# Layer 3's routing and row scatter moved into its attention blocks, image by image

## The edit

Layer 3's normalization, expert choice, slots and row scatter are cut into four images. Those of image b-1 are called from inside the block of image b: on VectorE at row tiles 2, 3 and 6 (and the slots at row tile 0 of the block after), on ScalarE at tiles 4, 5 and 7, on TensorE at 4, 5 and 7. What concerns the last image, and the slots of the third, comes after attention. In both attentions VectorE keeps the splits of the first image alone; for the others ScalarE writes the first bfloat16 parts from PSUM beside the raw values, and GpSimd does the subtractions and copies. In layer 3 ScalarE alone copies the transposed weights out of PSUM. GpSimd's queue in layer 3 holds the splits, row parts and scatters in the order shown. `finish_route` is the tail of `route` of before (counts and tile indices).

```diff
+                def first_image_parts():
+
+                    cols = slice(0, L)
+                    dve.wait_ge(S["qk_raw"], f * RAWS + 1)
+                    nc.vector.tensor_copy(k_parts[:, 0, cols], k_raw[:, 0, :]).then_inc(S["k1_part"], 1)
+                    dve.wait_ge(S["k1_part"], f + 1)
+                    nc.vector.tensor_tensor(k_rest[:, 0, :], k_raw[:, 0, :], k_parts[:, 0, cols], ALU.subtract)
+                    nc.vector.tensor_copy(q_parts[0][:, cols], q_raw[:, 0, :]).then_inc(S["q1_part"], 1)
+                    dve.wait_ge(S["q1_part"], f + 1)
                     nc.vector.tensor_copy(q_parts[1][lo, cols], q_parts[0][lo, cols])
-                    nc.vector.tensor_tensor(q_rest[hi, h, :], q_raw[hi, h, :], q_parts[0][hi, cols], ALU.subtract).then_inc(S["qk_rest"], 1)
-
...
-                        dve.wait_ge(S["pT_ready"], n0 + i + 3)
-                        dve.wait_ge(S["av_ready"], n0 + i + 1)
-                        m = min((i + 1) * P, HALF) if f else HALF
-                        nc.vector.tensor_copy(PT[:, i % 2, 0:m], ps[:, 6, 0:m]).then_inc(S["ev_dve"], 1)
-                        if more and i == 1 and b:
-                            key_parts(b + 1)
-                        if more and i == 2:
-                            query_parts(b + 1)
-                        if more and i == 4:
-                            third_parts(b + 1)
+                        if not f:
+                            dve.wait_ge(S["pT_ready"], n0 + i + 3)
+                            dve.wait_ge(S["av_ready"], n0 + i + 1)
+                            nc.vector.tensor_copy(PT[:, i % 2, 0:HALF], ps[:, 6, :]).then_inc(S["ev_dve"], 1)
                         if i == 5:
                             aside(b)
+                        if f and b >= 2 and i == 0:
+                            slots_of(b - 2)
+                        if f and b and i == 2:
+                            centred(b - 1)
+                        if f and b and i == 3:
+                            normed(b - 1)
+                        if f and b and i == 6:
+                            choose(b - 1)
...
-                key_parts(0)
-                query_parts(0)
-                key_parts(1)
-                third_parts(0)
+                first_image_parts()
...
+            def centred(r):
+
+                t = slice(r * T, (r + 1) * T)
+                s, x = lnst_all[:, 0, t], xr_all[:, t, :]
+                link(nc.vector.tensor_reduce(s, x, AX.X, ALU.add))
+                link(nc.vector.scalar_tensor_tensor(cen_r[r], wide(s, C), -1.0 / C, x, ALU.mult, ALU.add))
+                link(nc.vector.tensor_tensor(tn_r[r], cen_r[r], cen_r[r], ALU.mult))
+                link(nc.vector.tensor_reduce(s, tn_r[r], AX.X, ALU.add))
+
+            def normed(r):
+
+                s, v, rs, tmp = (lnst_all[:, k, r * T:(r + 1) * T] for k in (0, 1, 2, 3))
+                link(nc.vector.tensor_scalar(v, s, 1.0 / C, 1e-5, ALU.mult, ALU.add))
+                rsqrt(dve, link, rs, v, tmp)
+                nc.vector.tensor_tensor(tn_r[r], cen_r[r], wide(rs, C), ALU.mult).then_inc(S["ln5_ready"], 1)
+
+            def choose(r):
+
+                tiles = slice(r * T, (r + 1) * T)
+                lg, top, topi, idxf = lg_all[:, tiles, :], top_all[:, tiles, :], topi_all[:, tiles, :], idxf_all[:, :, tiles]
+                dve.wait_ge(S["lg5_ready"], 1 + 2 * r + 1)
+                link(nc.vector.tensor_copy(lg.rearrange("p (h t) e -> p t h e", h=2), ps[:, 0, 0:EXP_TILES].rearrange("p (t h e) -> p t h e", h=2, e=E)))
...
+                for t in range(T):
+                    last = nc.vector.max(top[:, t, :], lg[:, t, :])
+                link(last)
+                apart()
+                for t in range(T):
+                    last = nc.vector.max_index(topi[:, t, :], top[:, t, :], lg[:, t, :])
+                link(last)
+                link(nc.vector.tensor_copy(idxf.rearrange("p k t -> p t k"), topi[:, :, 0:2]))
+                nc.vector.tensor_tensor(lg, lg, wide(top[:, :, 0], E), ALU.subtract).then_inc(S["lgd5_ready"], 1)
+                one = [gts_all[:, k, tiles] for k in range(2)]
...
+                    link(nc.vector.tensor_tensor(one[k], rows(iota8[:], T), wide(idxf[:, k, :], E), ALU.is_equal))
+                nc.vector.tensor_tensor(by_t(chosen_b[:, r * EXP_TILES:(r + 1) * EXP_TILES]), one[0], one[1], ALU.add).then_inc(S["routed"], 1)
+
+            def slots_of(r):
+
+                tiles = slice(r * T, (r + 1) * T)
+                one = [gts_all[:, k, tiles] for k in range(2)]
+                lg, scratch8 = lg_all[:, tiles, :], gate_all[:, tiles, :]
+                w0, s, e1 = (lnst_all[:, k, tiles] for k in (3, 5, 6))
+                dve.wait_ge(S["lge5_ready"], 1 + r + 1)
+                link(nc.vector.tensor_tensor(scratch8, one[1], lg, ALU.mult))
+                nc.vector.tensor_reduce(s, lg, AX.X, ALU.add)
+                link(nc.vector.tensor_reduce(e1, scratch8, AX.X, ALU.add))
+                link(nc.vector.tensor_scalar(w0, e1, 1.0, None, ALU.add))
+                link(nc.vector.scalar_tensor_tensor(w0, s, 1e-9, w0, ALU.mult, ALU.add))
...
+                nc.vector.tensor_tensor(row_buf[r][1][:, :, 96], e1, w0, ALU.mult).then_inc(S["routed"], 1)
+
+                dve.wait_ge(S["lg5_ready"], 1 + 2 * r + 2)
+                link(nc.vector.tensor_copy(by_e(totals[r]), ps[:, 0, EXP_TILES:2 * EXP_TILES].rearrange("p (t e) -> p e t", e=E)))
...
+                link(nc.vector.tensor_tensor(totals[r], running[r], totals[r], ALU.subtract))
+                link(nc.vector.scalar_tensor_tensor(by_t(places[r]), rows(iota8[:], T), float(CAP), totals[r].rearrange("p (e t) -> p t e", t=T), ALU.mult, ALU.add))
+                link(nc.vector.tensor_tensor(places[r], places[r], ps[:, 0, 0:EXP_TILES], ALU.add))
+                for k in range(2):
+                    link(nc.vector.tensor_tensor(scratch8, one[k], by_t(places[r]), ALU.mult))
+                    link(nc.vector.tensor_reduce(s, scratch8, AX.X, ALU.add))
+                    nc.vector.tensor_copy(slot_idx[:, k, tiles], s).then_inc(S["routed"], 1)
...
+            link(nc.vector.memset(reset, 1.0))
+            link(nc.vector.memset(by_e(reset)[:, :, 0:1], 0.0))
             attention(1, lambda b: None)
+            slots_of(B - 2)
+            centred(B - 1)
+            normed(B - 1)
+            choose(B - 1)
+            slots_of(B - 1)
             dve.wait_ge(S["attended_in"], 2 * B)
-            route()
+            finish_route()
...
+            def copy_keys(f):
+
+                hi = slice(C, P)
+                pool.wait_ge(S["k1_part"], f + 1)
+                nc.gpsimd.tensor_copy(k_parts[hi, 2, 0:L], k_parts[hi, 0, 0:L]).then_inc(S["qk1_copied"], 1)
+                pool.wait_ge(S["qk1_copied"], f + 1)
+
+            def far_parts(f, b):
+
+                lo, hi = slice(0, C), slice(C, P)
+                h, cols = b % 2, slice(b * L, (b + 1) * L)
+                pool.wait_ge(S["qk_raw"], f * RAWS + (2 if b == 1 else 2 + QUARTERS * (b - 1)))
+                if b == 2:
+                    pool.wait_ge(S["qk3_part"], f + 1)
+                step(nc.gpsimd.tensor_copy(k_parts[hi, 2, cols], k_parts[hi, 0, cols]))
+                step(nc.gpsimd.tensor_tensor(k_rest[:, h, :], k_raw[:, h, :], k_parts[:, 0, cols], ALU.subtract))
+                step(nc.gpsimd.tensor_tensor(q_rest[hi, h, :], q_raw[hi, h, :], q_parts[0][hi, cols], ALU.subtract))
+                nc.gpsimd.tensor_copy(q_parts[1][lo, cols], q_parts[0][lo, cols]).then_inc(S["far_rest"], 1)
+                pool.wait_ge(S["far_rest"], f * (B - 1) + b)
+                pool.wait_ge(S["qk2_part"], f * B + b + 1)
+                step(nc.gpsimd.tensor_tensor(q_parts[1][hi, cols], q_rest[hi, h, :], q_parts[0][hi, cols], ALU.subtract))
+                nc.gpsimd.tensor_tensor(k_parts[lo, 2, cols], k_rest[lo, h, :], k_parts[lo, 1, cols], ALU.subtract).then_inc(S["far_parts"], 1)
+                pool.wait_ge(S["far_parts"], f * (B - 1) + b)
...
+            copy_keys(0)
+            for b, splits in enumerate(((0,), (1, 2), (3, 4))):
+                far_parts(0, b + 1)
                 for q in splits:
...
+            pool.wait_ge(S["moe_done"], 1)
+            for r in range(B):
+                for k in range(2):
+                    step(nc.gpsimd.iota(row_buf[r][k][:, :, XROW - 1], [[P, T]], base=SPARE + k * B * L + r * L, channel_multiplier=1, allow_small_or_imprecise_dtypes=True))
+
+            def row_parts(r):
+
+                parts = [buf.bitcast(BF16) for buf in row_buf[r]]
+                pool.wait_ge(S["row_parts"], 2 * r + 1)
+                nc.gpsimd.tensor_tensor(rest_r, tn_r[r], parts[0][:, :, C:2 * C], ALU.subtract).then_inc(S["x_rest_ready"], 1)
+                pool.wait_ge(S["x_rest_ready"], B + r + 1)
+                pool.wait_ge(S["row_parts"], 2 * r + 2)
+                for k in range(2):
```

(190 more changed lines are left out.)

76 lines of the change are left out of this document (22 added, 54 removed).

## The computation

```python
# layer 1: one-head softmax attention over the 1,024 tokens of an image (scores = scale * q k^T)
# layer 2: 16-head linear attention, then a top-2 mixture of 8 experts
t = t + _L3_attn_ref(_ln_t(t), WQ, WK, WV)      # causal softmax, one head
t = t + _L3_ffn_ref(_ln_t(t), router_w, w1, w2, w3)

def _L3_ffn_ref(x, router_w, w1, w2, w3):
    logits = flat @ router_w.T                  # 4,096 tokens x 8 experts
    probs = softmax(logits)
    topk_probs, topk_idx = top_k(probs, 2)
    topk_probs = topk_probs / (sum(topk_probs) + 1e-09)
    gates = one-hot of topk_idx, weighted by topk_probs
    y = (silu(flat @ w1) * (flat @ w3)) @ w2    # hidden size 682, per expert
    return sum over experts of gates * y
```

## Where the time went without the edit

| what | value |
|---|---|
| measured time, median of 3 runs | 2241.49 us (2236.99 to 2241.74) |
| the profiled execution's own time | 2240.0 us |
| its span | 2238.2 us |
| busy: PE, DVE, ACT, POOL | 76%, 67%, 40%, 53% of the span |
| layer 1's attention, 1016 to 1207 us | of 191 us: PE busy 175.78, DVE 101.87, ACT 77.22, POOL 62.04 |
| layer 3's attention, 1645 to 1817 us | of 172 us: PE busy 137.86, DVE 122.19, ACT 49.37, POOL 8.11 |
| from there to the expert loop, 1817 to 1957 us | of 140 us: PE busy 16.15, DVE 44.51, ACT 14.09, POOL 68.83 |

### One profiled run, no edit

The page is one execution under the profiler, slowest core; times in us unless marked ns, Lnnn a source line. Parts: engine busy times, 40 slices in busy tenths (PEclk is TensorE's granted clock), DMA queues, the critical chain, the costliest instruction groups (busy, mean ns, idle before and its releaser), DMA issues.

```text
span 2238.2 us, 22402 instructions
## 1 busy us (share of the span) xinstructions
PE 1694.9 (76%) x7999; PEld 899.1 (40%) x7999; DVE 1489.4 (67%) x1747; ACT 889.6 (40%) x1163; POOL 1179.4 (53%) x657
## 2 busy tenths in 40 slices
PE   3887788888888788877996692499958860099996
PEld 1222232233222222235775462322435650077774
DVE  5988989898899988974656738722267774033333
ACT  3545655564646454424432110355423230044342
POOL 2988988898888888872350116200000005745653
PEclk7988988898989898888988555699969875599998
DMA  6655555665565555586130001100000000266665
GB/s 154 202 185 199 208 185 193 205 206 175 196 202 194 182 195 186 196 265 174 35 103 1 0 1 35 54 0 0 1 0 1 1 1 26 84 223 237 234 234 158
DMA packets 126881, 287.20 MB, mean 128 GB/s; under 512 B 41818, under 2 KB 74395, under 8 KB 121611
## 3 DMA queue, kind: packets, MB, share of 16 engines
q1 hardware_dynamic: 113818, 222.07, 30.7%
q0 software_dynamic: 12032, 63.37, 8.1%
q10 hardware_dynamic: 928, 0.44, 0.1%
HBM read 251.38 MB, written 36.01 MB: 128 GB/s over the span
## 4 chain that ended last, share of the span: by engine, by line
PE 48%; DVE 24%; POOL 10%; issue 10%; ACT 5%; SPq 2%; DMA 1%; DVEq 0%; POOLq 0%; ACTq 0%
PE ps L1545 13%; PE ps L2012 7%; POOL gbuf L1140 4%; DVE xs L627 4%; PE ps L1938 4%; DVE gbuf L627 4%; PE ps L1805 3%; PE ps L2025 3%; PE ps L1774 3%; PE ps L1956 3%; DVE ps L610 3%; POOL slot_rows L1212 3%; POOL ebuf L1133 2%; PE ps L1791 2%; SPq L416 1%
## 5 line engine op out<-in xcount | busy, mean ns | idle before, releaser
L1545 PE MATMUL ps<-gbuf,ident 128*128 128x512 f32 x1024 | 533.0, 658 | 0.0
L1140 POOL TENSOR_TENSOR gbuf<-xs,c_sb 128x1024 f32<-128x1024 f32 x128 | 300.6, 2355 | 68.0 <-DVE xs L627 67.6
L1140 POOL TENSOR_TENSOR gbuf<-gbuf,c_sb 128x1024 f32<-128x1024 f32 x128 | 300.2, 2355 | 56.7 <-DVE gbuf L627 52.2
L1545 PEld LDWEIGHTS ps<-gbuf,ident 128*128 128x128 f32 x1024 | 200.0, 206 | 270.4 <-issue 259.5
L1545 PE MATMUL ps<-bc,sel 48*128 48x512 bf16 x352 | 119.0, 422 | 178.2 <-DVE xs L627 97.6
L1090 DVE TENSOR_TENSOR sel<-zs,ps 128x512 f32<-128x512 f32 x117 | 80.5, 688 | 246.2 <-PE ps L2012 246.2
L1161 POOL COPY gbuf<-gbuf 64x1024 bf16<-64x1024 bf16 x8 | 16.3, 2035 | 423.7 <-DVE gbuf L717 423.7
L610 DVE TENSOR_TENSOR ps<-ps,du 128x1024 f32<-128x1024 f32 x176 | 213.5, 1213 | 30.0 <-PE ps L1545 29.4
L627 DVE TENSOR_TENSOR_SCAN gbuf<-ebuf,ps 128x1024 f32<-128x1024 f32 x96 | 219.4, 2286 | 12.1 <-ACT ps L1303 0.5
L1303 ACT ACTIVATE ps<-delta,A_neg 128x1024 f32<-128x1024 f32 x80 | 89.3, 1117 | 293.9 <-DVE gbuf L627 196.2
L1303 ACT ACTIVATE ebuf<-delta,A_neg 128x1024 f32<-128x1024 f32 x176 | 192.8, 1136 | 14.9 <-DVE gbuf L627 8.2
(11 more groups left out here) (373 smaller groups left out, 3172.5 us busy)
## 6 DMA issues: line engine op xcount, KB each, us to landing
c_sb<-bc_rows SPq DMA_DIRECT2D x256, 512.0 KB, 3.8
du<-bc_rows SPq DMA_DIRECT2D x80, 512.0 KB, 5.6
slot_rows<-blank SPq DMA_DIRECT2D x16, 784.0 KB, 11.0
expert_rows<-w_first SPq DMA_DIRECT2D x32, 192.0 KB, 5.0
Xpad<-in_W SPq DMA_DIRECT2D x8, 704.0 KB, 4.9
b_part_rows<-b_parts SPq DMA_DIRECT2D x16, 192.0 KB, 3.8
expert_rows<-zs SPq DMA_DIRECT2D x16, 192.0 KB, 4.8
xin<-in_x SPq DMA_DIRECT2D x8, 256.0 KB, 6.1
```

Of the source, the lines that this page charges most:

```text
L1140: nc.gpsimd.tensor_tensor(hc[:, u % RING, :], hs[u % RING], c_sb[:, u % RING, :], ALU.mult).then_inc(S["hc_ready"], 1)
L1545: last = mm(ps[0:n, first + h, :], lhsT, rhs[:, h * HALF:(h + 1) * HALF], start=start, stop=stop, **kw)
```

## On the chip

The edit hardly moved the run time (+0.29%).

| | before | after |
|---|---|---|
| median of 14 runs | 2239.85 us (2236.71 to 2242.39) | 2246.35 us (2241.83 to 2249.78) |
| ratio to before, 95% interval | | 1.0029 [1.0021, 1.0037] |
| span of the profiled execution | 2238.2 us | 2246.8 us |
| layer 1's attention, first to last values matmul | 155.3 us | 175.0 us |
| layer 3's attention, first scores to last values | 149.8 us | 213.3 us |

The large move happened: the stretch behind attention lost 74.3 us. Layer 3's attention gave back 63.5 us of it and layer 1's 19.7 us. With some tenths elsewhere this is the 8.6 us between the spans.

A forecast was written before the change was run, and what follows sets the result against it. In layer 3, attention and then routing with 64 serial scatters were taken to count; layer 1's attention was called TensorE-bound. -76 + 39 - 7 = -44 us on 2241 gave about 2196 us, 8 in 10 between 2172 and 2216.

The forecast's parts named there:

- 76 us saved behind attention: Behind layer 3's attention: routing and scatters to the last scatter take 52 us in place of 128, 76 us less.
- 39 us given back inside it: Layer 3's attention: four blocks of 32, 44, 68 and 43 us, 187 in place of about 148.
- 7 us gained in layer 1: Layer 1's attention, bound by TensorE, gains some 7 us from splits taken off VectorE.
- ScalarE's stall in image 3: Layer 3's attention: ScalarE waits 26 us at row tile 5 for GpSimd's row-part subtraction; 6 us likewise in image 2.
- counter-case of 2250 us: Scatters beside busy VectorE cost twice 1.26 us, stalls lengthen, GpSimd's splits arrive late: 2250 us; slower by over 0.2%: 0.04.
- Splits off VectorE save 8 us an image in layer 3: Layer 3's attention: VectorE loses about 8 us of splits an image; GpSimd takes them at about 2 us each, mostly hidden.
- Routing inside the blocks: Layer 3's attention: VectorE gets about 14 us of small routing operations an image.

## Looking back

### Why the prediction was wrong

The prediction said 2196 us, from 76 us saved behind attention, 39 us given back inside it and 7 us gained in layer 1. (The terms add up to -44 us, which on 2241 is 2197.) The measured time was 2246.35 us, 0.3% above before. **The main cause:** what was saved behind layer 3's attention, 74.3 us, was spent again inside the two attentions, 63.5 us in layer 3 and 19.7 us in layer 1. Against the forecast, layer 1 is 26.7 us worse, layer 3's attention 24.5 and the stretch behind it 1.7. Two gains from work taken off VectorE were counted that were not there, and eight small operations beside GpSimd's new work were not counted at all.

- **Behind attention: right.** 52 us to the last scatter in place of 128 were forecast. The last scatter started 54.6 us after the last values matmul, and the stretch fell from 141.0 to 66.7 us.
- **ScalarE's stall in image 3: right, to a tenth.** 26 us were forecast for a subtraction queued on GpSimd behind two split operations and 16 scatters, and 26.09 us measured; 6 us were forecast for image 2 and 5.81 us measured. With the subtraction put ahead of the scatters the wait was 5.8 us and the kernel took 2230.21 us. The counter-case of 2250 us lies near the measured time by luck: it rested mainly on scatters at twice their 1.26 us beside a busy VectorE, and they kept 1.26 us.
- **Splits off VectorE save 8 us an image in layer 3, and on GpSimd they are mostly hidden: wrong, and the largest miss there.** The step took a drop in VectorE's busy time for a drop in the block's time. With the splits and the copies moved as in the change, but all routing behind attention, the four blocks took 146.3 us in place of 149.8: 3.5 us, not 24. In image 1 TensorE is busy 35 to 37 of 40 to 42 us with or without them; the table of the profile before had shown TensorE at 137.86 of 172 us. In images 2 and 3 GpSimd's share is not hidden: in each block TensorE stood idle for 3.2 us until GpSimd's last split ended, and in image 2 it went on at half clock to the block's end, so that this block grew by 2.0 us while image 3's fell by 4.3. In image 4, which never had splits, each row tile waits for the row maximum, the exponentials and the masked product in turn, and taking the copies out of PSUM off VectorE changed nothing, 29.2 us in both.
- **Layer 1 gains 7 us: wrong in sign, it lost 19.7 us, the largest miss of all.** The step looked at how busy the engines were and not at which operations would run beside GpSimd's. Eight small scalings of expert weights on VectorE rose from 2.19 to 13.92 us beside two split operations and five on expert weights, which the splits had pushed back in GpSimd's queue, and TensorE came out of the wait at half clock: 3.52 us for the 16 values matmuls that take 1.84 us otherwise. With only these scalings moved to row tile 2, where GpSimd stands idle, they took 345 ns each again, layer 1's attention 156.3 us and the kernel 2230.16 us. Against 155.3 us before, the gain of 7 us was not there either, as expected of an attention that the prediction itself called bound by TensorE.
- **Routing inside the blocks: the mechanism was right, its price a little low.** Beside ScalarE's two waits, 29 us were left for it in the forecast's blocks (187 us, less 126 for the blocks without splits, less 32). Against the run with all routing behind attention it cost 67 us with both waits, so some 35 us beside them. Its 14 us on VectorE an image were right: 13.6 us in image 4. What the sum lacked was TensorE: its own turns of the tokens, and its clock.

The last point can be read from image 4's block, which has no stall. It takes 50.3 us against 29.2 without routing. These are the pieces of the chain of waits in it that count (start, us, what):

```profile
1849.54 2.60 PE ps L1893 x6
...
1853.38 0.14 DVE gate L837
...
1864.16 0.60 DVE lnst L797
...
1869.12 0.09 DVE lnst L805
...
1875.69 2.64 PE ps L1818 x16
...
1885.55 0.13 DVE lg L814
...
1892.42 3.09 PE ps L1920 x14
...
1896.00 3.53 PE ps L1920 x16
```

From the four VectorE rows on, the chain runs along VectorE for 4.5, 2.8, 3.2 and 3.2 us: slots, centring, norm and choice, 13.6 us. Turning the tokens takes TensorE 2.6 us. The values matmuls take 3.09 and 3.53 us in place of 1.61 and 1.85, and two groups of scores 2.60 us where the groups at full clock take 1.32, together 5.7 us more at the half clock. These pieces come near the 21.1 us of difference, but they are no full account, since the chain takes another way than before: there it ran in image 4 along VectorE for 17.4 us, ScalarE for 5.6 and TensorE for 4.8, and now along VectorE for 21.6 us and TensorE for 27.5, with nothing on ScalarE. That VectorE's part counts nearly one for one is shown for the centring by making its four operations twice in three blocks: 8.4 us more work made the blocks 8.1 us longer. The share of the clock was only read from these rows; no run held the clock up while leaving the routing in.

The granted clock fell with TensorE's pauses: it was 1.00 in image 4's block before, where TensorE was busy 25.57 of 29.4 us and its longest pause was 1.5 us, and 0.74 after, with four pauses of 1.95 to 3.86 us (in brackets, with what ended them; start, us, engine, line, operation):

```profile
1858.56 0.69 PE L1906 MATMUL ps<-ident,delta 128*128 128x128 f32 x2 [3.86 <-DVE delta L747]
1868.04 0.66 PE L1906 MATMUL ps<-ident,delta 128*128 128x128 f32 x4 [1.95 <-DVE delta L747]
1873.41 0.76 PE L1906 MATMUL ps<-ident,delta 128*128 128x128 f32 x5 [2.38 <-DVE delta L747]
...
1890.24 1.97 PE L1906 MATMUL ps<-ident,delta 128*128 128x128 f32 x8 [3.68 <-DVE delta L747]
```

The Trainium skill, "TensorE: Matmul & The Clock Gate", section "Why this matters for your kernels", advises to leave no long pauses between bursts of matmuls, as they bring the clock back to half; the trace agrees, with 3.52 us behind such pauses for matmuls that take 1.85 us at the full clock.

With both repairs, the queue's order and the place of the scalings, the kernel took 2213.75 us, 1.2% less than before the change. That is not 18 us short of the forecast but some 38: the forecast had counted the 26 us stall, of which 20 were repaired here. Of the 38 us, about 20 are the splits' gain in layer 3 that was not there and 8 the one in layer 1; the rest is the higher price of routing inside the blocks and a longer stretch behind them.

### What to carry to other kernels

- An engine's busy time in a block is not the block's bound. To price work taken off an engine, follow one iteration's chain, and ask when the engine that takes it over will be done; here 28 us less of VectorE gave 3.5 us, with TensorE waiting 3.2 us twice for the moved splits. Work put between the steps of that chain counts almost in full, even on an engine that is idle a third of the time: 8.4 us more of it cost 8.1.
- When an in-order queue gets long work (16 scatters, 20 us), put ahead of it whatever another engine waits for. When GpSimd gets new elementwise work, look for VectorE operations on SBUF in the same stretch, also ones that the change doesn't touch, and for GpSimd's own older work that the new work pushes back beside them.

### What the runs showed of the hardware

Some VectorE operations that read their inputs from SBUF alone were held until the elementwise GpSimd operation beside them ended. The scalings show it (345 ns each alone, up to 3,014 ns beside GpSimd; each of seven ended 0.15 us after one of GpSimd's seven), and so does the mask in layer 3's attention, 128x128 of two SBUF inputs, 292 ns as a rule. ScalarE's exponentials, on which the mask waits, and VectorE after the change:

```profile
1717.20 1.12 ACT L1475 ACTIVATE delta<-ps,rowmax 128x1024 f32<-128x1024 f32 x1 [2.99 <-DVE rowmax L736]
```

```profile
1718.35 2.04 DVE L746 TENSOR_TENSOR delta<-delta,tri 128x128 f32<-128x128 f32 x1 [1.18 <-ACT delta L1475]
1720.43 1.22 DVE L747 SCALAR_TENSOR_TENSOR delta<-ps,delta 128x1024 f32<-128x1024 f32 x1
```

and GpSimd beside it:

```profile
1718.12 2.13 POOL L1198 TENSOR_TENSOR du<-xs,gbuf 128x1024 f32<-128x1024 f32 x1
```

The mask, ready at 1718.3 with ScalarE's result, ends at 1720.4, just after GpSimd's subtraction ends at 1720.25. The row maximum, which reads PSUM, took 1.21 to 1.23 us with or without GpSimd beside it. Not every operation on SBUF was held: three sums of a later normalization, 128x1024 from SBUF, took their usual 1.22 us beside a GpSimd operation on two tensors (at 1372.4, 1380.2 and 1407.5). The Trainium skill, "GPSIMD Engine Reference", section "8. Key points", says that GpSimd shares its SBUF interfaces with VectorE and meets contention with VectorE instructions in a two-port mode or with two SBUF inputs; the trace agrees for two SBUF inputs, with the mask's 0.29 us grown to 2.04. The scalings, with one tensor and a column of factors, were held too, 2.19 us grown to 13.92; no row shows which of the page's two kinds they are. The scatters' issue on GpSimd did not slow VectorE noticeably: image 4's first rows beside them kept their 0.22 to 0.70 us, and a scatter kept its 1.26 us.
